# A two-layer cross-attention kernel on eight cores: loads cut into contiguous key ranges, one range transposed on TensorE, the mask flag by matmul, and a written-out order of instructions on each engine

**Trace summary.** One profiled execution on the slowest core, in us unless ns is written; L12 is line 12 of the kernel. 1 busy time (PEld: TensorE's weight loads), 2 busy tenths in 40 slices (PEclk: granted clock), 3 DMA queues, 4 the chain that ended last, 5 costly groups with the idle time before them and its releaser, 6 DMA issues.

```text
span 126.8 us, 2194 instructions; the slowest of 8 cores (123.4 to 126.8 us)
## 1 busy us (share of the span) xinstructions
PE 110.0 (87%) x792; PEld 91.4 (72%) x792; DVE 68.7 (54%) x206; ACT 59.5 (47%) x148; POOL 13.5 (11%) x28
## 2 busy tenths in 40 slices
PE   6747989629899999979998999999999999998940
PEld 6511378302699886969997999999997988978920
DVE  0602444061708799989579899967779500141010
ACT  0000790520396484546697787759377323502100
POOL 3000325022310060130000000000002000020000
PEclk9975699995999999999999999999999999999995
DMA  4999987999999500000071000000000000001010
GB/s 119 192 286 312 349 236 151 329 265 373 355 341 329 204 18 0 0 0 5 0 258 72 0 5 0 0 3 0 5 0 0 0 0 5 0 3 44 10 43 6
DMA packets 4752, 13.70 MB, mean 108 GB/s; under 512 B 892, under 2 KB 2688, under 8 KB 4352
## 3 DMA queue, kind: packets, MB, share of 16 engines
q1 hardware_dynamic: 4736, 13.50, 34.0%
HBM read 13.24 MB, written 0.26 MB: 106 GB/s over the span
## 4 chain that ended last, share of the span: by engine, by line
PE 49%; DVE 19%; DMA 16%; SPq 6%; issue 4%; ACT 3%; DVEq 0%; ACTq 0%
DMA ctxT<-in_ctxt 16%; PE ps L985 6%; PE ps L894 6%; PE ps L993 5%; SPq L221 5%; PE ps L969 4%; PE ps L932 4%; DVE ctxT L639 4%; PE ps L945 3%; DVE q_lo L632 3%; DVE ctxT L650 3%; PE ps L961 3%; PE ps L946 3%; PE ps L947 3%; PE ps L824 3%
## 5 line engine op out<-in xcount | busy, mean ns | idle before, releaser
L409 ACT ACTIVATE ctxT<-ctxT,cmin 128x375 f32<-128x375 f32 x28 | 17.0, 607 | 4.7 <-DVE cmin L639 4.3
L656 DVE TENSOR_TENSOR pT_lo<-ps,pT_hi 125x384 fp32r<-125x384 f32 x28 | 15.5, 553 | 5.1 <-ACT pT_hi L416 4.8
L824 PE MATMUL ps<-ctxT,q0T 128*64 128x500 f32 x24 | 10.1, 973 | 6.9 <-DMA ctxT<-in_ctxt 6.9
L639 DVE CUSTOM_DVE_ANT_0 ctxT<-ps,mbias 128x375 f32<-128x375 f32 x28 | 15.0, 539 | 1.3 <-PE ps L923 0.9
L416 ACT ACTIVATE pT_hi<-ps 125x384 fp32r<-125x384 f32 x28 | 13.6, 485 | 3.0 <-PE ps L932 3.0
L932 PE MATMUL ps<-ident,ctxT 128*125 128x128 f32 x84 | 13.7, 273 | 0.1
L650 DVE TENSOR_SCALAR ctxT<-ctxT,rsum 128x375 f32<-128x375 f32 x28 | 12.6, 450 | 1.0
L932 PEld LDWEIGHTS ps<-ident,ctxT 128*125 128x125 f32 x84 | 12.7, 186 | 0.4 <-DVE ctxT L650 0.3
L921 PE MATMUL ps<-cT_hi,q_hi 128*128 128x376 f32 x28 | 11.6, 413 | 0.6 <-DVE cmin L639 0.5
L945 PE MATMUL ps<-pT_hi,cn_hi 125*128 125x256 f32 (+1 forms) x36 | 11.8, 328 | 0.1
L824 PEld LDWEIGHTS ps<-ctxT,q0T 128*64 128x64 f32 x24 | 1.9, 194 | 12.9 <-DMA ctxT<-in_ctxt 8.1
(11 more groups left out here) (104 smaller groups left out, 190.0 us busy)
## 6 DMA issues: line engine op xcount, KB each, us to landing
ctx<-in_ctx SPq DMA_DIRECT2D x4, 768.0 KB, 14.1
ctxT<-in_ctxt SPq DMA_DIRECT2D x6, 500.0 KB, 13.6
wq<-in_wq SPq DMA_DIRECT2D x2, 512.0 KB, 14.4
wo<-in_wo SPq DMA_DIRECT2D x1, 1024.0 KB, 18.7
ctxT<-in_w SPq DMA_DIRECT2D x1, 1024.0 KB, 10.5
wq<-in_w SPq DMA_DIRECT2D x1, 1024.0 KB, 5.9
pack<-in_rows SPq DMA_DIRECT2D x1, 901.0 KB, 14.5
wkT<-in_wkt SPq DMA_DIRECT2D x1, 512.0 KB, 14.0
```

Source lines behind the costliest of these rows:

```text
L409: nc.scalar.activation(v, v, ACT.Exp, bias=cmin[:, n:n + 1], scale=-1.0, accum_out=sums[:, n:n + 1]).then_inc(a_exp, 1)
L639: v.tensor_tensor_reduce(out=sc[:, n % RING, :], in0=ps[:, SB[n % 2], ODD:ODD + CH], in1=mbias[:, b, :], scale=-1.0, scalar=-NEG, op0=ALU. ...
L656: v.tensor_tensor(pT_lo[0:KP, u % 2, :, cols], transposed(n), pT_hi[0:KP, u % 2, :, cols].bitcast(fp32), ALU.subtract).then_inc(v_pT, 1)
L824: ins = mm(ps[SP * j:SP * j + SP, SET[h] + c, 0:BANK0], q0T[:, h * 128 + SP * j:h * 128 + SP * j + SP], ctxT[:, J * h + j, c * BANK0:(c + ...
```

**Starting point.**

| | us |
|---|---|
| median of 3 runs | 127.94 (126.88 to 130.12) |
| profiled execution: span of the slowest core, which is its time | 126.8 |
| spans of the 8 cores | 123.4 to 126.8 |
| TensorE busy over the span (matmul) | 110.0 (87%) |
| VectorE busy | 68.7 (54%) |
| ScalarE busy | 59.5 (47%) |
| GpSimd busy | 13.5 (11%) |
| DMA moved | 13.70 MB, 4752 packets, 892 of them under 512 B |

**Task.**

```python
# layer 0: one head over all 1500 keys, no mask
memory_proj = einsum('bme,de->bmd', memory, W_mem)
attn = softmax(einsum('bnd,bmd->bnm', x, memory_proj) / sqrt(256))
ctx0 = einsum('bnm,bmd->bnd', attn, memory_proj)
gate = sigmoid(concat([x, ctx0]) @ W_gate.T + b_gate)   # einsum('bnf,df->bnd')
x = rmsnorm(x + gate * ctx0, norm_w)
# layer 1: 16 heads of 64, masked keys
q = (layernorm(x, ln_q) @ Wq) / 8;  k, v = split(memory @ Wkv)
sim = where(media_mask, q @ k.T, finfo.min)
x = x + tanh(attn_gate) * (softmax(sim) @ v) @ Wo
x = x + tanh(ff_gate) * gelu(layernorm(x, ln_ff) @ W1) @ W2
```

**Modification.** Loads: the transposed context is laid out on the host by half and range, so that one range of a half is one contiguous 4,000-byte row per partition (it was two of 2,000 bytes). The natural context of half 0 is laid out by range as well; its first range is no longer loaded but made from the transposed one, by 8 transposes on TensorE and two copies. The loads of half 1's ranges alternate with the two halves of Wq; the mask's last 375 keys are replicated on the host, and loaded later, after Wk; the bias of the gate is a row of its own; Wo comes after half 1's layer 0 has been through.

Layer 0 of half 0: each range's exponentials use the range's own maximum, so that transposes and context products of a range start before the others are scored; three weights, exp(range maximum minus the maximum), join the three partial contexts. Half 1 keeps the one maximum, with buffers of its own for the transposed probabilities. 

Flag: the four rows' flags are summed by a 4x1 matmul and read from PSUM, without the small DMA. The mask bias is computed on GpSimd, not on ScalarE. A scaling of W_mem by 0.5 becomes the scalar of an existing addition.

Order: the loops that placed side work between tiles become flat lists for TensorE, ScalarE and VectorE. Scores of half 1's first two ranges stand ahead of half 0's row transposes, the third after them; half 1's probabilities are transposed after both absorbing stages. The output projection, the queries and the hidden layer are cut into smaller parts; half 0's second layernorm moves behind the last tile. Tile shapes and the number of tiles stay.

```diff
-        ctx = sb("ctx", [128, NB, NT, E])
-        ctxT = sb("ctxT", [128, NB, M])
-        ctxT_flat = ctxT.rearrange("p b m -> p (b m)")
+        wz = sb("wz", [128, D])
+        bgate = sb("bgate", [1, D])
+
+
+        ctx0 = sb("ctx0", [128, 3, J, 4, E])
+        ctx1 = sb("ctx1", [128, J, NT, E])
+        ctxT = sb("ctxT", [128, HALVES, 3, J, BANK0])
...
+        NATB = (3, 4)
+        CB = (6, 6, 5)
...
             def load_ctxT(h, c):
-                k = slice(c * BANK0, (c + 1) * BANK0)
-                load(ctxT[:, J * h:J * h + J, k], ctxt_in[J * h:J * h + J, :, k].rearrange("b p m -> p b m"),
-                     ctxT_in[h][c])
+                load(ctxT[:, h, c].rearrange("p j m -> p (j m)"), ctxt_in[h, c], ctxT_in[h][c])
 
             def load_ctx(b):
-                load(ctx[:, b, :, :].rearrange("p t e -> p (t e)"), ctx_in[b], ctx_in_s[b])
+                load(ctx1[:, b - J, :, :].rearrange("p t e -> p (t e)"), ctx_in[b - J], ctx_in_s[b - J])
+
+            def load_natural(c):
+                load(ctx0[:, c].rearrange("p j t e -> p (j t e)"), nat_in_d[c - 1], nat_in[c - 1])
+
+            def load_wq(k):
+                cols = slice(4 * 128 * k, 4 * 128 * (k + 1))
+                load(wq[:, :, cols], wq_in_d[:, :, cols], wq_in[k])
 
             load(pack1[:, :], xt_wmem, pack1_in)
             load(mrow[:, :], mask, mrow_in)
-            for c in range(3):
-                load_ctxT(0, c)
+            load_ctxT(0, 0)
+            load_ctxT(0, 1)
+            load_ctxT(0, 2)
+            load_natural(1)
+            load_natural(2)
             load(pack2[:, :], gate_w, pack2_in)
-            load_ctx(0)
-            load_ctx(1)
             load(pack3[:, :], rows, pack3_in)
-            sp.dma_start(mask_u8[:, :, :], bass.AP(mask.tensor, mask.offset + LAST, [[0, 128], [M, NB], [1, CH]])
-                         ).then_inc(mask_in, 16)
-            sp.wait_ge(v_flag, 1)
-            sp.dma_start(flag_row[0:1, :], flags[:, :]).then_inc(flag_in, 16)
-            for c in range(3):
-                load_ctxT(1, c)
-            for k in range(2):
-                cols = slice(4 * 128 * k, 4 * 128 * (k + 1))
-                load(wq[:, :, cols], wq_in_d[:, :, cols], wq_in[k])
+            load(bgate[0:1, :], bias_row, bias_in)
+            load_ctxT(1, 0)
+            load_wq(0)
+            load_ctxT(1, 1)
+            load_wq(1)
+            load_ctxT(1, 2)
             load(wkT[:, :, :], wkt_in_d, wk_in)
+            load(mask_u8.rearrange("p b m -> p (b m)"), mask_tail, mask_in)
             load_ctx(2)
             load_ctx(3)
             load(wv[:, :, :], wv_in_d, wv_in)
-            load(wo[:, :, :], wo_in_d, wo_in)
-
-            sp.wait_ge(pe_s0, 3 * HALVES)
+            sp.wait_ge(pe_s0[1], 3)
             sp.wait_ge(p_cT, HALVES)
             load(w2, w2_in_d, w2_in)
+
+            sp.wait_ge(pe_c0[1], 3)
+            load(wo[:, :, :], wo_in_d, wo_in)
 
             sp.wait_ge(pe_q, 2 * HALVES)
             load(w1[:, :, :], w1_in_d, w1_in)
...
+            def mask_bias(b):
+                pool.wait_ge(mask_in, 16)
+                g.tensor_scalar(mbias[:, b, :], mask_u8[:, b, :], 1.0, -NEG, ALU.subtract,
+                                ALU.mult).then_inc(p_mask, 1)
...
+            def context_in(j):
+                act.wait_ge(pe_nat[j], 1)
+                nc.scalar.activation(ctx0[0:KP, 0, j].rearrange("p t e -> p (t e)"), ps[0:KP, NATB[j], :],
+                                     ACT.Copy).then_inc(nat_T[j], 1)
...
+            def exp0(h, c):
                 if h:
-                    act.wait_ge(pe_c0, h)
-                nc.scalar.activation(p0T[0:KP, 512:1024], ps[0:KP, SET[h] + 1, :], ACT.Copy).then_inc(a_p0T, 1)
+                    act.wait_ge(v_max0[1], 1)
+                    act.wait_ge(pe_p0T[0], c + 1)
+                    shift = nmax0[:, 1:2]
+                else:
+                    act.wait_ge(v_m3[0], c + 1)
+                    shift = m3[:, 0, c:c + 1]
+                nc.scalar.activation(p0[:, c * BANK0:(c + 1) * BANK0], ps[:, SET[h] + c, 0:BANK0], ACT.Exp,
+                                     bias=shift, accum_out=s3[:, h, c:c + 1]).then_inc(a_p0[h], 1)
+
+            def weights0():
+                act.wait_ge(v_max0[0], 1)
+                nc.scalar.activation(w3[:, :], m3[:, 0, :], ACT.Exp, bias=nmax0[:, 0:1], scale=-1.0).then_inc(a_w3, 1)
...
+            table()
+            context_in(0)
+            exp0(0, 0)
             context_hi(0)
-            exp0(0)
-            probs0_in(0)
+            exp0(0, 1)
+            exp0(0, 2)
+            weights0()
             values_hi(0)
-            act.wait_ge(pack3_in, 16)
-            nc.scalar.activation(gates[:, :], gates_in, ACT.Tanh).then_inc(a_gate, 1)
-            act.wait_ge(mask_in, 16)
-            nc.scalar.activation(mbias[:, :, :], mask_u8[:, :, :], ACT.Identity, bias=bias_neg[:, :],
-                                 scale=-NEG).then_inc(a_mask, 1)
+            gates_tanh()
             gate(0)
             squares(0)
             rows_in(0)
             context_hi(1)
-            queries_in(0, (0,))
-            exp0(1)
-            queries_in(0, (1,))
-            queries_hi(0, 0)
-            probs0_in(1)
-            queries_hi(0, 1)
+            exp0(1, 0)
+            exp0(1, 1)
+            queries_in(0, 0)
+            exp0(1, 2)
+            queries_in(0, 1)
+            queries_hi(0, 0, 0)
+            queries_hi(0, 0, 1)
+            queries_hi(0, 1, 0)
+            queries_hi(0, 1, 1)
+            probs0_in(1, 1)
+            values_hi(1)
...
+            def general_in():
+                dve.wait_ge(pe_flag, 1)
+                v.tensor_scalar(slow_row[:, :], ps[0:1, 5, 0:1], 1.0, None, ALU.min).then_inc(v_slow, 1)
...
+            def contexts0_join(c):
+                dve.wait_ge(pe_c0[0], 3 if c == 2 else 2)
+                part = ps[:, CB[c], c * E:(c + 1) * E]
+                if c == 0:
+                    dve.wait_ge(v_v3, 1)
+                    v.tensor_scalar(c0[:, 0, :], part, v3[:, 0:1], None, ALU.mult).then_inc(v_c0s, 1)
+                else:
+                    dve.wait_ge(v_c0s, c)
+                    v.scalar_tensor_tensor(out=c0[:, 0, :], in0=part, scalar=v3[:, c:c + 1], in1=c0[:, 0, :],
+                                           op0=ALU.mult, op1=ALU.add).then_inc(v_c0 if c == 2 else v_c0s, 1)
...
+            queries0_in()
             any_attended()
-            dve.wait_ge(pe_q0, 1)
-            v.tensor_scalar(q0T[:, :], ps[:, 6, 0:HALVES * 128], float(D) ** -0.5, None, ALU.mult).then_inc(v_q0, 1)
+            maxima0(0, 0)
             find_general()
-            maxima0(0)
+            context_in(1)
+            maxima0(0, 1)
             probs0_in(0, 0)
+            general_in()
+            maxima0(0, 2)
+            maximum0(0)
+            probs0_in(0, 1)
             sums0(0)
             probs0_in(0, 2)
-            dve.wait_ge(pack3_in, 16)
-            v.tensor_scalar(wmz[:, 1, :], wmT, 0.5, None, ALU.mult).then_inc(v_wz, 1)
-            dve.wait_ge(pe_wz, 1)
-            v.tensor_copy(wmz[:, 0, :], ps[:, 5, 0:D]).then_inc(v_wz, 1)
-            contexts0_in(0)
+            contexts0_join(0)
+            contexts0_join(1)
+            gate_weights_in()
+            contexts0_join(2)
             contexts0_T_in(0)
-            dve.wait_ge(pack3_in, 16)
-            fuse(0)
-            dve.wait_ge(flag_in, 16)
-            v.tensor_reduce(slow_row[:, :], flag_row[:, :], AX.X, ALU.max).then_inc(v_slow, 1)
+            gated(0)
+            fused(0)
+            scaled(0)
+            spread(0)
+            maxima0(1, 0)
+            maxima0(1, 1)
             hat(0)
+            rms(0)
             rows_in(0)
-            rms(0)
-            maxima0(1)
+            maxima0(1, 2)
+            maximum0(1)
+            sums0(1)
+            queries_lo(0, 0, 0)
+            queries_lo(0, 0, 1)
             probs0_in(1, 0)
-            queries_lo(0, 0)
-            sums0(1)
-            probs0_in(1, 2)
-            queries_lo(0, 1)
+            queries_lo(0, 1, 0)
+            queries_lo(0, 1, 1)
...
+            def any_general():
+                pe.wait_ge(v_flag, 1)
+                pe.wait_ge(v_q0, 1)
+                pe.wait_ge(p_const, 2)
+                mm(ps[0:1, 5, 0:1], flags[:, :], one4[:, :], start=True, stop=True).then_inc(pe_flag, 1)
+
...
+            def context_T(j):
+                pe.wait_ge(p_const, 1)
+                pe.wait_ge(ctxT_in[0][0], 16)
+                for t in range(4):
+                    ins = tr(ps[0:KP, NATB[j], t * 128:(t + 1) * 128], ctxT[:, 0, 0, j, t * KP:(t + 1) * KP],
+                             ident[:, :])
+                ins.then_inc(pe_nat[j], 1)
+
+            def scores0(h, c):
                 pe.wait_ge(v_q0, 1)
+                pe.wait_ge(ctxT_in[h][c], 16)
+                if h and c < 2:
+                    pe.wait_ge(nat_T[c], 1)
+                elif h:
```

(345 more changed lines are left out.)

562 lines of the change are left out of this document (295 added, 267 removed).

**Outcome.** Change in run time: -3.4%.

The changed kernel took 123.44 us (median; 122.95 to 124.14), the kernel before 128.28 us (126.88 to 130.12) beside it: 0.966 of the time, interval 0.958 to 0.975. Some executions run in a slower state of the chip; ratios and their intervals leave them out, medians and ranges do not. The profiled execution of the changed kernel took 122.95 us, with spans of 119.1 to 121.1 us on its cores; so a time is some 2 us longer than the longest span, and the table ahead of the prediction, which took the span of 126.8 us for the time, is off by that.

A forecast was written before the change was run, and what follows sets the result against it. Loads bound the kernel up to 28.6 us, then TensorE; 3 us for the ranges, 2.3 for the rows and 1.57 for the transposes make 6.9 us, from about 127.7 to 121.0 us, 8 times in 10 between 118.0 and 124.2.

The forecast's parts named there:

- Loads bound the kernel until the second half's ranges land, then TensorE does: Whole kernel: loads bound it up to 28.6 us, then TensorE, busy 54.5 of the tiles' 56.3 us.
- The ranges land 3 us earlier: Loads ahead of the tiles: half 1's context ranges land 3 us earlier, 2.7 from the mask's packets plus 0.3 net.
- the second term: Loads of half 1's ranges: longer packets against 0.2 MB more to move, a net gain of 0.3 us.
- 2.3 us for the scores in the way of half 0's rows: TensorE ahead of the tiles: half 0's rows, ready at 29.1 us, wait for scores until 32.07; some 2.3 us go.
- 1.57 us for the transposes between the absorbing stages: TensorE ahead of the tiles: half 1's transposes leave the place between the absorbing stages, starting the first tile 1.57 us earlier.
- Nothing from the tiles, nothing from the last stage: Tiles and last stage: 1.8 us of idle TensorE counted as nothing, as new ScalarE waits may cost as much; last-stage matmuls unchanged.
- The way to no gain: Tiles: TensorE waiting on VectorE opens 0.5 us holes at 12 attend groups, eating 6 us, ending at 127 us (within 2%: 0.09).
- The starting point: Time of the kernel before, from which the forecast gain was taken: about 127.7 us.

**Why the forecast had the side right and the gain too large.**

**What made the kernel faster.** The main cause is the form of one small load. The mask's last keys were replicated by the DMA in 512 rows of 375 bytes, ahead of the second half's context in the queue. With nothing else changed in the kernel before, loading the same 0.19 MB at the same place as 1,500-byte rows took it from 129.63 to 126.09 us (0.973, interval 0.963 to 0.983); the whole change gave 4.8 us. In the changed kernel, the old form and place together cost 3.5 us. The page of the kernel before had shown it: two slices at 236 and 151 GB/s between slices at 349 and 329, which read 337 and 314 with the long rows. The Trainium skill, page DMA: Bandwidth & Descriptors, section Specifications, wants at least 512 bytes for the line rate, since below it the DMA reads, modifies and writes. The trace agrees in that a stretch with the 375-byte rows ran at 108 GB/s and the rest at about 300, and does not show the mechanism.

**The other parts.** Making the first natural range on TensorE, and not loading it, was worth 1.9 us (123.71 against 125.61 with it loaded again). TensorE's new order ahead of the tiles was worth 2.6 us at equal clock (2.8 when undone), of which the tiles gave back 0.85; with that order undone in the changed kernel the time ratio was 0.978 and not 0.966, some 1.5 us, with overlapping intervals. The last stage gave 1.24 us on every core: 0.78 us as half 0's output matmuls fill the wait for half 1's second layernorm, 0.46 us as work moved ahead of it. These parts don't add up to the 4.8 us, as two things took time back: TensorE's clock, which the runs priced, and the 1.05 MB of Wq that now stand ahead of the third range. The latter is argued from bytes (3.4 us at the 306 GB/s of those slices) and not tried; the queries need both loads in any case. Not tried alone either were half 0's softmax by range, the flag by matmul and the flat lists inside the tiles.

**Step by step.**
- "Loads bound the kernel until the second half's ranges land, then TensorE does": right. In the tiles TensorE is busy 20.00 of 20 us.
- "The ranges land 3 us earlier": mis-sized. The third range is scored 1.28 us earlier on the mean of 8 cores (27.83 against 29.11). The sum had 2.7 us for the mask's packets and 0.3 us net for longer packets against 0.2 MB more. The long rows alone, in the kernel before, gave 2.05 us (27.07), with the same 6.42 MB up to the third range. The changed kernel has 6.62 MB up to there and is 0.76 us later than that, of which 0.2 MB at 306 GB/s explain 0.65 us: by these means the second term has the wrong sign. The rate of the rest was put too high: near 340 GB/s, where the changed kernel moved 284 to 317 in the slices from 9 to 24 us. The Trainium skill, page DMA: Bandwidth & Descriptors, section Specifications, puts the memory's limit at about 358 GB/s a core. The trace's mean of 306 with all 8 cores loading stays under it, while one slice of 3 us in the kernel before reads 373; there the measurement decides, and the figure is no ceiling for so short a time.
- "2.3 us for the scores in the way of half 0's rows": 1.4 us. TensorE has to wait for the third range in any case, so only what then stood behind it, two transposes and a copy, was to be won. The price was also read from a core whose granted clock was 0.55 to 0.60 there, where a range takes up to 1.9 us and not 1.06.
- "1.57 us for the transposes between the absorbing stages": 1.4 us, but for another reason than was given. They still stand ahead of the first score on TensorE; what they delayed was the second absorbing stage, whose low parts VectorE has to finish before it masks the first tile (they start 8.07 us after the queries with the transposes between, 7.18 us without).
- What the sum left out: the clock. Between 22 and 28 us TensorE was idle for most of the time (3.8 of 6 us on core 0), waiting for the ranges, and 7 of 8 cores then had a granted clock of 0.5, that is 1.2 GHz: scores of 1.06 us took 1.93, queries of 3.8 took 5.0 to 5.9. From the third range's scores to the first tile those seven needed 11.2 to 12.2 us, and the one that kept its clock 9.2. With 15 filler matmuls in the waits all eight needed 9.2. The kernel before had such a fall too, on 6 of 8 cores, but it cost less: 12.57 us on the mean of all cores against 11.81 on the two that kept the clock, where the changed kernel has 11.42 against 9.23. So of 2.58 us won at full clock 1.43 went back, and 1.15 were left. The Trainium skill, page TensorE: Matmul & The Clock Gate, section What's actually happening, has the throttled state as the default, with activity releasing it. The trace agrees, with levels 0.5 and 1.00 and the fall after idle stretches.
- "Nothing from the tiles, nothing from the last stage": both gave, 0.53 and 1.24 us.
- The way to no gain, holes at each attend group because VectorE lags behind a fixed list: it did not happen.

The start was forecast 6.9 us earlier and came 2.44; the 1.77 us of the tiles and the last stage, put at nothing, made up for part of it, and that was luck: without them the kernel would have taken some 125.2 us, outside the range that was given (118.0 to 124.2). Hence 123.44 us and not 121.0, a gain of 4.8 us and not 6.7. The starting point was also put 0.6 us too low (127.7 against 128.28).

**What to carry to other kernels.**

Look in the slices of the page for a dip of the transfer rate while the queue is full, and count the packets under 512 bytes: here a load of 0.19 MB cost 2.05 us or more, and one of 0.52 MB in long rows 1.65 us. When an engine's order is changed ahead of a load, price only what stands behind the load, since the wait for it stays. And when a change lets TensorE run dry for some microseconds before its densest work, take the clock into the sum; fillers held it here, but they pay only where they end before the work behind them is ready.

**What the runs showed of the hardware.**

- 512 rows of 375 bytes, 0.19 MB, delayed what stood behind them by 2.05 us (kernel before, form alone) and 3.2 us (changed kernel, form and place), with the DMA engines of core 5 only 0.51 to 0.65 busy by the record.
- The core that was late at half 1's scores lost no time by it: core 3 of the changed kernel scored the first two ranges back to back at 24.85 us, where the others scored the first at 20.5 to 21.6 us, kept its clock, and masked its first tile at 38.24 us, just ahead of core 6 (38.26 us) and of all others.
- The spread of the cores arises wholly ahead of the first tile (38.24 to 40.31 us); from there to the last result every core needs 77.5 us.
